# A second feed-forward half, a weight split and a first expert half placed inside the recurrence steps

**Trace summary.** The page is one execution under the profiler, slowest core; times in us unless marked ns, Lnnn a source line. Parts: engine busy times, 40 slices in busy tenths (PEclk is TensorE's granted clock), DMA queues, the critical chain, the costliest instruction groups (busy, mean ns, idle before and its releaser), DMA issues.

```text
span 1750.9 us, 47280 instructions
## 1 busy us (share of the span) xinstructions
PE 1652.3 (94%) x17747; PEld 960.1 (55%) x17747; DVE 926.0 (53%) x4293; ACT 526.4 (30%) x2023; POOL 385.6 (22%) x1030
## 2 busy tenths in 40 slices
PE   5557999999999999999999999999999999997999
PEld 3444454544555566666666666666666666663443
DVE  5996643331455555555555555555555555553422
ACT  1442230320333333333333333333333333331211
POOL 3334321220000122222222222222222222222311
PEclk8558999999999999999999999999999999997999
DMA  8430000000300000000000000000000000000000
GB/s 323 166 106 8 1 1 0 1 1 9 123 0 0 0 0 0 0 0 0 0 0 0 0 0 0 0 0 0 0 0 0 0 0 0 0 0 1 1 25 25
DMA packets 17363, 34.51 MB, mean 20 GB/s; under 512 B 7476, under 2 KB 8675, under 8 KB 17332
## 3 DMA queue, kind: packets, MB, share of 16 engines
q1 hardware_dynamic: 17332, 34.10, 5.4%
HBM read 32.00 MB, written 2.10 MB: 19 GB/s over the span
## 4 chain that ended last, share of the span: by engine, by line
PE 88%; DVE 8%; issue 2%; POOL 1%; ACT 1%; SPq 1%; DMA 0%; POOLq 0%; DVEq 0%; ACTq 0%
PE bank L1188 27%; PE bank L1073 11%; PE bank L1256 10%; PE bank L1088 6%; PE bank L1232 5%; PE bank L1200 4%; PE bank L1184 4%; PE bank L1206 3%; PE bank L1214 2%; PE bank L1242 2%; PE bank L1219 2%; PE bank L1178 2%; PE bank L1054 1%; DVE xn L559 1%; DVE smax L609 1%
## 5 line engine op out<-in xcount | busy, mean ns | idle before, releaser
L1188 PE MATMUL bank<-krep,identb 128*128 128x512 f16 (+1 forms) x2048 | 604.8, 373 | 0.0
L1256 PE MATMUL bank<-krep,uh 128*128 128x128 f32 x1024 | 215.8, 323 | 0.4 <-DVE krep L764 0.4
L1256 PEld LDWEIGHTS bank<-krep,uh 128*128 128x128 f32 x1024 | 150.0, 188 | 107.8 <-DVE krep L764 91.0
L493 POOL TENSOR_TENSOR sscale<-ex,rinv 128x8 f32 x256 | 50.7, 198 | 645.5 <-DVE rinv L755 645.5
L1188 PEld LDWEIGHTS bank<-krep,identb 128*128 128x128 bf16 x2048 | 171.0, 97 | 8.1
L764 DVE TENSOR_TENSOR krep<-inv,ahn 128x128 f32<-128x128 f32 x512 | 162.3, 356 | 0.0
L1073 PE MATMUL bank<-xT,wbig 128*128 128x512 f16 x672 | 158.2, 387 | 3.6 <-DVE xT L591 3.6
L963 ACT ACTIVATE xs<-gat 64x8 f32<-64x8 f32 x256 | 53.1, 207 | 285.9 <-DVE gat L771 285.9
L743 DVE TENSOR_TENSOR rs<-bank,rin 128x8 f32<-128x8 f32 x256 | 42.7, 167 | 177.5 <-PE bank L1206 177.5
L955 ACT ACTIVATE interT<-bank 128x128 f16<-128x128 f32 x256 | 70.9, 277 | 200.7 <-PE bank L1200 200.7
L1232 PEld LDWEIGHTS bank<-eh,krep 128*128 128x128 f16 x2048 | 67.7, 96 | 102.3 <-ACT eh L960 102.3
(11 more groups left out here) (205 smaller groups left out, 3150.9 us busy)
## 6 DMA issues: line engine op xcount, KB each, us to landing
wbig<-d_gate_qT SPq DMA_DIRECT2D x4, 896.0 KB, 10.0
wbig<-d_up_qT SPq DMA_DIRECT2D x4, 896.0 KB, 20.8
wbig<-d_down_qT SPq DMA_DIRECT2D x1, 3584.0 KB, 30.6
d_out<-x_sb SPq DMA_DIRECT2D x8, 256.0 KB, 2.0
sscale<-d_gate_sT SPq DMA_DIRECT2D x2, 896.0 KB, 8.5
interT<-d_gate_sT SPq DMA_DIRECT2D x2, 896.0 KB, 14.9
sscale<-d_up_sT SPq DMA_DIRECT2D x2, 896.0 KB, 4.2
interT<-d_up_sT SPq DMA_DIRECT2D x2, 896.0 KB, 4.2
```

The source lines that it names most:

```text
L1188: mm(bank[1][:, 0:n], identb[:], hg2[:, 0].rearrange("p h g -> p (h g)")[:, 0:n], start=True, stop=True)
L1256: mm(bank[0][:, 0:P], uh[:, h, :], qv[:, h, :, :], start=False, stop=False, skip_group_check=True)
```

**Starting point.**

- median of 3 runs: 1757.52 us (1752.98 to 1757.66)
- span of the profiled execution: 1750.9 us
- busy, whole span: PE 94%, DVE 53%, ACT 30%, POOL 22%
- 446.10 to 1574.70 us (steps): 1128.60 us; PE busy 1128.15, DVE 636.05, ACT 380.40, POOL 228.76; granted clock 1.00
- chain that ended last, by engine: PE 88%, DVE 8%, issue 2%
- the same, by line: L1188 (`keep_busy`) 27%, L1073 (gate and up) 11%, L1256 10%, L1088 (down) 6%
- L1188, one matmul, mean: 373 ns, x2048
- L1073 and L1088, one matmul, mean: 387 ns each
- L652 (first product of the gating, 128x512): 688 ns on DVE

**Task.**

```python
x = x + attention(layernorm(x), ctx, ctx)                 # 32 heads, 64 keys
x = x + ffn(layernorm(x))                                 # int4 weights, 512 -> 1792 -> 512, silu(gate) * up, then down
x = x + recurrence(ctx, layernorm(x))                     # 256 steps, below
x = x + experts(layernorm(x))                             # 16 experts of 56, top 2, as 512 -> 896 -> 512 with routing weights

def step(carry, tgt):                                     # one of 256, in series
    s, c, alpha = carry
    f = conv(alpha, conv_w)
    e = einsum('a,bta->bt', va, tanh(enc_proj + (s @ Wa_s.T)[:, None, :] + f @ Wa_f.T + ba))
    alpha_new = softmax(where(mask, e, -1e30))
    g = alpha_new @ hbatch
    y = tanh(g @ L_gy_w.T + L_gy_b + s @ L_sy.T) @ L_yy_w.T + L_yy_b
    ig, fg, cg, og = split(tgt @ L_ys.T + s @ L_ss.T + g @ L_gs_w.T + L_gs_b)
    c_next = sig(fg) * c + sig(ig) * tanh(cg)
    s_next = sig(og) * tanh(c_next)
    return (s_next, c_next, alpha_new), y
```

**Change tried.** Work that lay outside the steps becomes a generator (`background`) on each engine. TensorE takes one unit, one matmul as a rule, in each place of `keep_busy`; VectorE takes one piece (half a tile, 256 columns) behind the maximum and one behind the low part of the state; ScalarE takes one piece behind the exponentials and one behind the last tanh. A table of steps says when each piece is due. Placed there are: the gate, up and down products of the feed-forward layer's second half, its residual, layer norm and gate inputs; the split of the expert weights (loaded in 22 pieces, split on ScalarE and VectorE in place of GpSimd); the first half's prelude, routing, expert layer and residual. Behind the steps stay the prelude and the expert layer of the second half. The steps are unrolled instead of looped, the step's small results share banks so that three banks more are free, the last of a step's eight places has 256 columns where it had 512 and never holds work, the first place has 512 columns instead of 384 when it holds work, the masks wait for the reciprocal, and the last step ends after its sum.

```diff
+        def first_step(it):
+
+            return 1 + 4 * it
+
+        DOWN0 = 61
+        SPLIT = 104
+        PRELUDE = 131
+
+        def expert_step(it):
+
+            return 162 + 5 * it
+
+        DOWN1 = 200
...
+                layernorm(4 * B + b, b)
+                if b == 0:
+                    dve.wait_ge(s["setup_in"], 16 * SETUP)
+                    masks()
+                if b == 1:
+                    dve.wait_ge(s["scale_ready"], 1)
+                    in_parts(lss3[:], lssT[:])
+                    in_halves(was2[:], wasT[:])
+                if b == 2:
+                    dve.wait_ge(s["setup_v"], 1)
+                    in_halves(vae2[:], vae[:].rearrange("p h b -> p (h b)"))
+                    dve.wait_ge(s["setup_cp"], 1)
+                    in_parts(enc3[:], enc[:])
+                    in_halves(hg2, hg[:])
...
+            halves = [slice(256 * half, 256 * half + 256) for half in range(2)]
+            now = [0]
+
+            def due(step, late):
+
+                while now[0] < 2 * step + late:
+                    yield
+
+            def gate_tile(it):
+                n, t = IT0 + it, first_step(it)
+                q = n % 2
+                for half, cols in enumerate(halves):
+                    yield from due(t + 4 + half, 1 - half)
+                    dve.wait_ge(s["th_done"], n + 1)
+                    dve.wait_ge(s["inter_done"], n - 1)
+                    nc.vector.scalar_tensor_tensor(act_sb[:, q, cols], tanh_sb[:, q, cols], 1.0, bank[3 + q][:, cols],
+                                                   ALU.add, ALU.mult).then_inc(s["gated"], 1)
+                    yield
+                for half, cols in enumerate(halves):
+                    yield from due(t + 5 + half, 1 - half)
+                    dve.wait_ge(s["gated"], 2 * it + half + 1)
+                    last = nc.vector.scalar_tensor_tensor(act_sb[:, q, cols], act_sb[:, q, cols], 0.5 / WSCALE ** 2, bank[5 + q][:, cols],
+                                                          ALU.mult, ALU.mult)
+                    if half == 1:
+                        last.then_inc(s["act_ready"], 1)
+                    yield
+                yield from hidden_low(n, it, t + 6)
...
+            def background():
+                for it in range(IT0):
+                    yield from gate_tile(it)
+                for b in range(B):
+                    t = DOWN0 + 8 * b + 8
+                    yield from residual(B + b, bank[3 + b], s["down_done"], B + b + 1, 1 / WSCALE, t)
+                    yield from norm(5 * B + b, B + b, t + 1)
+                for p in range(PIECES):
+                    _, staged, high, low = w1_piece(p)
+                    yield from due(SPLIT + p, 1)
+                    dve.wait_ge(s["split_high"], p + 1)
+                    nc.vector.scalar_tensor_tensor(low, staged, WSCALE, high, ALU.mult, ALU.subtract).then_inc(s["split_done"], 1)
+                    yield
+                for b in range(B):
+                    t = PRELUDE + 4 * b + 5
+                    yield from residual(b, bank[3 + b], s["yy_done"], b + 1, 1.0, t)
+                    yield from norm(6 * B + b, b, t + 1)
+                yield from routing(PRELUDE + 25)
+                yield from due(PRELUDE + 30, 1)
+                dve.wait_ge(s["wT_ready"], 1)
+                nc.vector.tensor_tensor(wT[0][1], bank[4][0:NE, :], wT[0][0], ALU.subtract).then_inc(s["wT_low_ready"], 1)
+                yield
+                for it in range(IT1):
+                    yield from expert_tile(it)
+                for b in range(B):
+                    yield from residual(b, bank[3 + b], s["down_done"], 2 * B + b + 1, 1 / WSCALE, DOWN1 + 3 * b + 3)
+
+            work = background()
+
+            def fill(l, late):
+
+                now[0] = 2 * l + late
+                next(work, None)
...
+                dve.wait_ge(s["eb_done"], l + 1)
+                nc.vector.tensor_reduce(nmx[:], bank[1][:, 0:T], AX.X, ALU.max, negate=True).then_inc(s["mx_ready"], 1)
+
+                fill(l, 0)
+
+                dve.wait_ge(s["ex_ready"], l + 1)
+                nc.vector.tensor_tensor(el[:], ex[:, par, :], eh[:], ALU.subtract).then_inc(s["el_ready"], 1)
...
+                nc.vector.tensor_tensor(sl[:], s2[:, 1 - par, :], sh[:], ALU.subtract).then_inc(s["sl_ready"], 1)
+
+                fill(l, 1)
...
+            swiglu(2 * IT0 + IT1, IT1, True)
+            for b in range(B):
+                add_residual(B + b, bank[6 + b % 2], s["down_done"], 3 * B + b + 1, 1 / WSCALE)
...
+            def tanh_tile(n, bk, ready, count, t):
+
+                yield from due(t, 0)
+                act.wait_ge(ready, count)
+                act.wait_ge(s["act_ready"], n - 1)
+                nc.scalar.activation(tanh_sb[:, n % 2, :], bk[:], ACT.Tanh, scale=0.5 / WSCALE).then_inc(s["th_done"], 1)
+                yield
+
+            def high_tile(n, it, t):
+
+                yield from due(t, 0)
+                hidden_high(n, it)
+                yield
+
+            def background():
+                for it in range(IT0):
+                    n, t = IT0 + it, first_step(it)
+                    yield from tanh_tile(n, bank[3 + n % 2], s["gu_done"], n + 1, t + 4)
+                    yield from high_tile(n, it, t + 6)
...
+                if l == S - 1:
+                    break
+
+                fill(l, 0)
+
+                act.wait_ge(s["g_ready"], l + 1)
+                nc.scalar.activation(xs[:, par, 4:12], gat[J:P, :], ACT.Tanh, scale=0.5)
+                nc.scalar.activation(tfi[:], gat[0:J, :], ACT.Tanh, scale=0.5).then_inc(s["tg_ready"], 1)
+                act.wait_ge(s["c_ready"], l + 1)
+                nc.scalar.activation(tc_sb[:], xs[:, 1 - par, 0:4], ACT.Tanh, scale=0.5).then_inc(s["tc_ready"], 1)
+
+                fill(l, 1)
...
+                for j in ([b - 1] if b >= 1 else []) + ([b] if b == B - 1 else []):
+                    for _ in gates_input(0, j):
+                        pass
+                    if j in (1, 2):
+                        setup(j)
...
-            gate_up(IT0, IT0, wg, wu, x_part, other=between())
             pe.wait_ge(s["setup_cp"], 2)
-
-            def last_gates(b):
-                for j in ([b - 1] if b >= 1 else []) + ([b] if b == B - 1 else []):
-                    for _ in gates_input(1, j):
-                        pass
-
-            down(2 * IT0, IT0, wd, B, last_gates)
-
-            for _ in range(16):
-                mm(bank[1][:], x_part[0][:, 0, 0:P], x_part[0][:, 0, :], start=True, stop=True)
...
+            def gate_up_tile(it):
+                n, t = IT0 + it, first_step(it)
+                unit = 0
+                for w, bk in ((wg, bank[3 + n % 2]), (wu, bank[5 + n % 2])):
+                    for kt in range(KT):
+                        for wi, xi in ((0, 0), (1, 0), (0, 1)):
+                            yield from due(t + unit // 6)
+                            if unit == 0 and it >= 2:
+                                pe.wait_ge(s["act_ready"], n - 1)
+                            last = mm(bk[:], w[wi][:, kt, it * P:(it + 1) * P], x_part[xi][:, kt, :],
+                                      start=(kt == 0 and wi + xi == 0), stop=(kt == KT - 1 and xi == 1))
+                            unit += 1
+                            if unit == 24:
+                                last.then_inc(s["gu_done"], 1)
+                            yield True
...
+            def background():
+                for it in range(IT0):
+                    yield from gate_up_tile(it)
+                yield from either(next_gates(), down_all())
+                yield from first_outputs()
+                yield from due(expert_step(0))
+                pe.wait_ge(s["expert_ready"], 1)
+                pe.wait_ge(s["split_done"], PIECES)
+                pe.wait_ge(s["wT_low_ready"], 1)
+                pe.wait_ge(s["xl_ready"], 3 * B)
+                for it in range(IT1):
+                    yield from expert_tile(it)
+                for b in range(B):
+                    yield from down_rows(b, IT1, w1d, 2 * IT0 + IT1, DOWN1 + 3 * b, 7)
...
+            def fill(units, rest=512):
+
+                for _ in range(units):
+                    if not next(work, False):
+                        keep_busy(rest)
...
+                last.then_inc(s["pre_done"], 1)
...
+                fill(1, 384)
+                pe.wait_ge(s["th_s"], l + 1)
+                for b in range(B):
+                    for h in range(2):
+                        last = mm(bank[1][b * TH:(b + 1) * TH, h * TH:(h + 1) * TH], vah[:, h, :], th_hi[:, b * TH:(b + 1) * TH],
+                                  start=False, stop=True, skip_group_check=True)
+                last.then_inc(s["eb_done"], 1)
+
+                pe.wait_ge(s["th_full"], l + 1)
+                for j in range(2):
+                    mm(bank[0][:, P:P + 8], th_hi, vae2[:, j, :], start=False, stop=False, skip_group_check=True)
```

(163 more changed lines are left out.)

552 lines of the change are left out of this document (330 added, 222 removed).

**After the run.** New time over old: 0.9149, so faster.

The changed kernel takes 1607.87 us (median of 4 runs, 1599.05 to 1612.92) against 1757.59 us; the ratio is 0.9149, 95% interval 0.9127 to 0.917. It is faster by 8.5%, but 48 us slower than the 1560 us predicted and outside the range of 1530 to 1595 us.

What follows compares the result with a forecast made beforehand. TensorE was taken to set the end. Savings of 120 us ahead of the steps, 75 us behind them and 1.5 us at the last step, summed as 196 us, took 1757.5 to 1561 us; predicted 1560 us, between 1530 and 1595 us.

Steps and rivals of the forecast that it cites:

- the work ahead of the steps goes: Before the first step: of 141.7 us holding the second half's layer, about 22 us stay, so 120 us go.
- one prelude stays exposed behind the steps: Behind the steps: the second half's prelude stays exposed where one stood before, 1578.30 to 1609.28 us in the old profile.
- the first half's expert layer goes: Behind the steps: of 77.7 us with this layer, 75 us go, with 3 us allowed for a slow first tile.
- the end of the last step: Last step: its cut end saves 1.5 us.
- The step I leave at 4.43 us: Inside the steps: each step keeps its 4.43 us, set by the chain of a step and its fillers together.
- A unit of work costs what the filler cost: TensorE inside the steps: real work put in a filler's place takes no more time than the filler did.
- the first place's 128 more columns: First place of a step: the additional columns cost perhaps 0.05 us in some 150 steps.
- the shorter last place and the missing loop branch: Each step: 256 fewer columns and no loop branch may give back as much as the first place costs, or more.
- The fetching of unrolled instructions: Inside the steps: might lengthen each step; 0.8 us on each of 256 would eat the gain. Chance of slower 0.02.
- way to the other side: Pieces and their waits, or instruction fetching, lengthen steps: 0.8 us each gives 1765 us or more, 0.08 us gives 1581 us.
- VectorE's and ScalarE's pieces fit in their idle times: Inside the steps: VectorE's pieces of about 0.35 us fit 0.58 us idle, ScalarE's of 0.6 us fit 1.12 us.

**Why the prediction was wrong.**

The main cause of the miss, and about half of it, is the granted clock of TensorE inside the steps. The clock, 1.00 throughout the steps of the kernel before, fell to half in places of the changed kernel: 22 of 255 steps had a mean below 0.985 (low steps), and they hold 23.5 of the 42.3 us by which the steps grew. Outside the first two steps it fell where TensorE is handed thin work in place of full 128-row, 512-column matmuls: matmuls of 16 rows, f32 transposes, the f32 pieces of the outputs, 16-column logits. With all of these exchanged for full matmuls, and the other engines' work as busy as before, the kernel took 1581.6 us, ratio 0.9008 instead of 0.9149, and 3 steps were low instead of 22. The difference of the ratios is 25 us of the 48 us missed; in the profiled executions the growth of the steps went from 42.3 to 23.6 us. The kernel would then have lain inside the predicted range. With only the 14 matmuls of 16 rows made full, the 35 steps of the expert tiles took 157.7 us instead of 164.5 and had no fall.

The Trainium skill, "TensorE: Matmul & The Clock Gate", section "What's actually happening", says that the clock has two states, 1.2 and 2.4 GHz. The windows here agree (0.50 and 1.00). PE's busy column does not foretell a fall: it was at 5.42 of 5.42 us in a step in which the clock fell, and at 4.49 of 4.51 us in the same step with 128 rows, in which it did not.

Point by point:

- That the work ahead of the steps goes, 120 us: right. The first step began at 327.25 us instead of 445.30, 118.1 us earlier.
- That one prelude stays exposed behind the steps and the first half's expert layer goes, with the end of the last step 76.5 us: right, 77.7 us. As before, a prelude stayed there, and 23.9 us at clock 0.50 stand in it in both kernels.
- "The step I leave at 4.43 us. A unit of work costs what the filler cost": this is the step that failed. On average a step took 4.59 us, 42.3 us in all. The equality holds for the full f16 units: gate and up steps ran at clock 1.00 and took 4.434 us where the first place was left to its 384 columns. It does not hold for thin units, whose price is the clock of what follows: 7 us in the 35 steps of the expert tiles, which went from 164.5 to 157.7 us with the 14 matmuls of 16 rows made full. The f32 units of the outputs also cost more at full clock (steps of 5.19 and 5.02 us, and of 4.48 and 4.71 us with full units).
- That the first place's 128 more columns cost some 0.05 us in 150 steps: the size was right, 4.488 against 4.434 us with that place left to its 384 columns. That the shorter last place and the missing loop branch would give it back was wrong: steps with fillers alone still take 4.43 us, and every eighth of them 4.78, some 2 us in the last 40 steps. In such a step VectorE is idle for 0.41 us ahead of one operation, with its operand ready:

```profile
1335.23 0.17 DVE L955 TENSOR_TENSOR g<-bank,rinv 128x8 f32<-128x8 f32 x1 [0.41 <-DVE rinv L947]
```

The fetching of unrolled instructions, which the prediction named as a way to the other side, fits this: the five such waits end at 1335.2, 1371.0, 1406.9, 1442.7 and 1478.5 us, and a transfer of 8192 bytes on a queue of instructions starts 0.7 us after each. From 480 to 1490 us, within the steps, there are 151 transfers on the instruction queues, and none from 480 to 1570 us in the kernel before, whose steps are a loop. No run changes this alone, so it is not shown as the cause.

- That VectorE's and ScalarE's pieces fit in their idle times: right in the main (with all pieces kept and the 16-row matmuls made full, the expert tiles' steps took 4.51 us on average, and the clock-1.00 steps of the layer norm, less GpSimd's part, took 4.45 us). The prediction overlooked GpSimd: its low part of an expert input (the f16 remainder of the float32 value), 1.15 us long, held up an addition of VectorE on the chain, which took 1.15 us instead of 0.17. With the low part cut to one column three steps went from 5.41 to 4.45 us. A fourth low part and a 0.92 us cast did the same in two more steps, which could be seen once the clock held (5.47 and 5.17 us).
- The range: the way to the other side named a lengthening by 0.08 us a step and gave 1581 us; the lengthening was 0.165 us in the profiled execution, and presumably more in the others, which took 8 to 14 us longer at a mean clock of 0.922 to 0.928 against 0.938. The upper end of 1595 us had no room for a clock that differs between stretches.

The rest of the 42.3 us, from windows of single steps: some 8 us the first place (0.054 us in some 150 steps, an estimate; the steps at full clock in both profiled executions took 7.4 us less in all with the place left to 384 columns), 3 us GpSimd in the three steps at full clock, and some 8 us of remainder: the f32 units, VectorE's waits of the kind shown above and other single steps, which no run took apart. Each of the first two was taken away by itself, in another kernel, and showed in its own steps. How many falls an execution gets differs (22, 16, 31, 23 and 23 low steps in one execution each of five kernels that kept most or all thin units), so the edits that touched something else could not show their gain in the whole.

**What to carry to other kernels.**

When unread matmuls that fill a latency-bound loop are exchanged for real work, look at how full each piece is, not only at how long it takes: here full tiles were nearly free (4.434 us a step against 4.426), and thin ones (few rows, f32 transposes, a few columns) cost the clock of the matmuls behind them. Ask of each piece on GpSimd which VectorE operation with two SBUF inputs will meet it. And judge such a change by windows of steps with the granted clock beside them; here the time of the whole hid gains of 3 to 8 us behind falls that came and went.

**What the runs showed of the hardware.**

- The granted clock fell to 0.50 in steps in which PE's busy time had no gap (5.42 of 5.42 us), behind two 16-row matmuls among full ones; with 128 rows in the same places it stayed at 1.00 through all 35 steps. Padding each thin unit with 384 unread columns halved the low steps (22 to 10) and did not end them.
- 256 more unread columns in the last place of the steps did not lower that number: 23 low steps with and without.
- With no thin units left, the one low step behind the first two (5.25 us, clock 0.67) came right behind a step of 5.41 us in which TensorE had been busy 4.53. Four other steps with such a wait had no fall behind them, so the cause of this one is open.
- An addition of 128x8 on VectorE with both inputs in SBUF, 0.17 us long, took 1.15 us beside a GpSimd subtraction of 128x512 (1.15 us) and 0.91 us beside a GpSimd cast of 16x896 (0.92 us).
